# Row sums behind the second key tile, and a zero-mean output weight in a fused decoder layer

## What was changed

In cross attention the row sums of the pair before are issued behind the second key tile of the weighted values instead of the first, and so is the wait for the fourth exponential. In the prologue, VectorE subtracts from each row of the output weight its mean over the 256 outputs, and from the output bias its mean; the residual has a mean of zero from the first norm, so the sum that enters the middle norm has it too. The middle norm's tile sum, mean matmul and deviation are dropped, and its tile `y2` is double-buffered and read directly. ScalarE's loop of the feed-forward phase takes two batches a turn.

```diff
@@ -89,7 +89,7 @@
         c["wfc"] = sb(whole, "wfc", [P, DK, HID], F32)
         c["tern"] = sb(whole, "tern", [P, HK, D], BF16)
         c["pscale"] = sb(whole, "pscale", [P, DK], F32)
-        c["y2"] = sb(whole, "y2_c", [P, DK, T], F32)
+        c["y2"] = sb(whole, "y2_c", [P, 2, DK, T], F32)
         ps = whole.enter_context(nc.psum_tensor("ps", [P, 8, T], F32))
         with ExitStack() as attention:
 
...
@@ -659,6 +660,7 @@
     st_ps, exp_out, pv_ps, pvc_out, acc_out = sem("st_ps"), sem("exp_out"), sem("pv_ps"), sem("pvc_out"), sem("acc_out")
     den_ps, log_out, recip0_out = sem("den_ps"), sem("log_out"), sem("recip0_out")
     wo_in, wo_split, next_in = sem("wo_in"), sem("wo_split"), sem("next_in")
+    wo_centred, bo_ps, bo_centred = sem("wo_centred"), sem("bo_ps"), sem("bo_centred")
...
@@ -860,7 +862,7 @@
                 queries_hi(g, g)
             values_out(0, True)
             shift_row(0)
-            act.wait_ge(wo_in, 16)
+            act.wait_ge(wo_centred, 2)
             act.activation(wo_hi[:], wo, ACT.Copy).then_inc(wo_split, 1)
             act.wait_ge(wo_split, 2)
             batch(0, True, False)
@@ -943,7 +945,7 @@
                 for m in range(DK):
                     dve.wait_ge(o_ps, DK * (2 * b + half) + m + 1)
                     if half == 0:
-                        dve.scalar_tensor_tensor(out=y2[:, m], in0=OUT[m], scalar=c["bo"][:, m:m + 1],
+                        dve.scalar_tensor_tensor(out=y2[:, m], in0=OUT[m], scalar=bo[:, m:m + 1],
                                                  in1=x_res[:, m], op0=ALU.add, op1=ALU.add).then_inc(o_out, 1)
                     else:
                         dve.tensor_tensor(y2[:, m], OUT[m], y2[:, m], ALU.add).then_inc(o_out, 1)
@@ -979,6 +981,14 @@
             for g in range(2):
                 keys_lo(g, g)
                 queries_lo(g, g)
+            dve.wait_ge(wo_in, 16)
+            dve.tensor_reduce(wo_sum[:], wo, AX.X, ALU.add).then_inc(wo_centred, 1)
+            dve.wait_ge(wo_centred, 1)
+            dve.scalar_tensor_tensor(out=wo, in0=wo_sum[:].rearrange("p (k o) -> p k o", o=1).to_broadcast([P, PAIRS, D]),
+                                     scalar=-1.0 / D, in1=wo, op0=ALU.mult, op1=ALU.add).then_inc(wo_centred, 1)
+            dve.wait_ge(bo_ps, 1)
+            dve.tensor_tensor(bo[:], c["bo"][:], ps[:, 3, 0:1].to_broadcast([P, DK]), ALU.subtract).then_inc(bo_centred, 1)
+            dve.wait_ge(bo_centred, 1)
             dve.wait_ge(consts, 2)
             negated_maxima(0, 0, 0)
             dve.wait_ge(wo_split, 1)
@@ -1117,11 +1127,11 @@
                     if nxt:
                         pe.wait_ge(nm_out, 8 * g + 12)
                         max_scores(g + 1, pn, 3)
-                    weighted_values(g, p, (0,))
+                    weighted_values(g, p, (0, 1))
                     pe.wait_ge(exp_out, 4 * g + 4)
                     if not head:
                         sums(g - 1, (p + 1) % 2)
-                    weighted_values(g, p, (1, 2, 3))
+                    weighted_values(g, p, (2, 3))
                     if nxt:
                         maxima_to_row(g + 1)
                     if nxt2:
...
@@ -1142,8 +1152,12 @@
                 if g:
                     pe.wait_ge(q_lo_out, g)
                 queries(0, g, g)
+            for m in range(DK):
+                mm = pe.matmul(ps[:, 3, 0:1], c["mean_w"][:], c["bo"][:, m:m + 1], start=(m == 0), stop=(m == DK - 1))
+            mm.then_inc(bo_ps, 1)
             values(0)
             pe.wait_ge(v_out, 8)
+            pe.wait_ge(bo_centred, 1)
             pe.wait_ge(q_lo_out, 2)
...
             def load(b):
-                sp.dma_start(y2[:], batch_cols(y2_dram, b)).then_inc(y_in, 16)
+                sp.dma_start(y2[:, b % 2], batch_cols(y2_dram, b)).then_inc(y_in[b % 2], 16)
 
             def store(b):
                 sp.wait_ge(x3_out, b + 1)
                 sp.dma_start(batch_cols(out, b), x3[:]).then_inc(stored, 16)
 
-            sp.wait_ge(dev2_out, 1)
             load(1)
-            sp.wait_ge(dev2_out, 2)
-            load(2)
-            with sp.Fori(3, B) as b:
-                sp.wait_ge(dev2_out, b)
+            for b in range(2, B):
+                sp.wait_ge(x2_out, b - 1)
                 load(b)
-                store(b - 3)
-            for b in (B - 3, B - 2, B - 1):
+                if b > 3:
+                    store(b - 4)
+            for b in range(B - 4, B):
                 store(b)
             sp.wait_ge(stored, 16 * B)
 
...
         def _(act):
-            def norm_square(dev, sq, dev_out, sq_out, sum_out, b, first):
-                act.wait_ge(dev_out, b + 1)
-                if not first:
-                    act.wait_ge(sum_out, b)
-                act.activation(sq[:], dev[:], ACT.Square).then_inc(sq_out, 1)
+            def norm2_square(b, par):
+                if par:
+                    act.wait_ge(y_in[1], 8 * (b - 1) + 16)
+                elif not (isinstance(b, int) and b == 0):
+                    act.wait_ge(y_in[0], 8 * b)
+                if not (isinstance(b, int) and b == 0):
+                    act.wait_ge(sq2_sum_out, b)
+                act.activation(sq2[:], y2[:, par], ACT.Square).then_inc(sq2_out, 1)
 
...
@@ -1300,13 +1314,15 @@
             act.preload_act_table_set("natural_log_exp_and_others")
             for k in range(DK):
                 act.activation(w_hi[:, k], c["wfc"][:, k], ACT.Copy).then_inc(w_round, 1)
-            norm_square(dev2, sq2, dev2_out, sq2_out, sq2_sum_out, 0, True)
+            norm2_square(0, 0)
             norm2_root(0, True)
-            batch(0, True, False, False)
-            batch(1, False, True, False)
-            with act.Fori(2, B - 1) as b:
-                batch(b, False, False, False)
-            batch(B - 1, False, False, True)
+            batch(0, 0, True, False, False)
+            batch(1, 1, False, True, False)
+            with act.Fori(2, B - 3, 2) as i:
+                batch(i, 0, False, False, False)
+                batch(i + 1, 1, False, False, False)
+            batch(B - 2, 0, False, False, False)
+            batch(B - 1, 1, False, False, True)
             norm3_root(B - 1, False)
 
         @block.vector
...
                 dve.tensor_tensor(total[:], tiles[:, 0], tiles[:, 1], ALU.add).then_inc(total_out, 1)
-
-            def sum_y2(b, first):
-                if not first:
-                    dve.wait_ge(y_in, 16 * b)
-                add_tiles(y2_sum, y2, y2_sum_out, mean2_ps, b, first)
 
             def sum_y3(b, first):
...
-
-            def deviate2(b, first):
-                dve.wait_ge(mean2_ps, b + 1)
-                if not first:
-                    dve.wait_ge(x2_out, b)
-                dve.tensor_tensor(dev2[:], y2[:], both(STAT2_T), ALU.subtract).then_inc(dev2_out, 1)
 
             def inverse_root(norm, est_out, rs_out, b):
 
@@ -1357,7 +1362,7 @@
                 inverse_root((STAT2, est2, inv2, rs2), est2_out, rs2_out, b)
                 if not (isinstance(b, int) and b < 2):
                     dve.wait_ge(y3_out, 2 * b - 2)
-                dve.scalar_tensor_tensor(out=x2[:, par], in0=dev2[:], scalar=-0.5, in1=both(rs2), op0=ALU.mult,
+                dve.scalar_tensor_tensor(out=x2[:, par], in0=y2[:, par], scalar=-0.5, in1=both(rs2), op0=ALU.mult,
                                          op1=ALU.mult).then_inc(x2_out, 1)
                 dve.wait_ge(x2_out, b + 1)
...
@@ -1417,8 +1420,6 @@
                     hidden_lo(b, i)
                 if not last:
                     normalise2(b + 1, 1 - par, False)
-                if not (last or next_last):
-                    sum_y2(b + 2, False)
                 if not first:
                     normalise3(b - 1, second)
 
...
 
-            sum_y2(0, True)
-            deviate2(0, True)
             weights_lo(0)
             sum_squares2(0, True)
             weights_lo(1)
             normalise2(0, 0, True)
-            sum_y2(1, False)
             batch(0, 0, True, False, False)
...
@@ -1448,14 +1446,10 @@
 
         @block.tensor
         def _(pe):
-            def mean2(b, first):
-                pe.wait_ge(y2_sum_out, b + 1)
+            def var2(b, first):
+                pe.wait_ge(sq2_sum_out, b + 1)
                 if not first:
                     pe.wait_ge(rs2_out, 2 * b)
-                pe.matmul(STAT2, c["mean_w"][:], y2_sum[:], start=True, stop=True).then_inc(mean2_ps, 1)
-
-            def var2(b):
-                pe.wait_ge(sq2_sum_out, b + 1)
                 pe.matmul(STAT2, c["mean_w"][:], sq2_sum[:], start=True, stop=True).then_inc(var2_ps, 1)
 
...
@@ -1489,8 +1483,6 @@
             def batch(b, par, first, second, last):
                 for i in (0, 1):
                     hidden(b, par, i, first)
-                if not last:
-                    mean2(b + 1, False)
                 for i in (2, 3):
                     hidden(b, par, i, first)
                 if not first:
```

(33 more changed lines are left out.)

## What the kernel has to compute

```python
def _layernorm(x, axis=-1, eps=1e-05):
    m = jnp.mean(x, axis=axis, keepdims=True)
    v = jnp.var(x, axis=axis, keepdims=True)
    return (x - m) / jnp.sqrt(v + eps)
...
# cross attention, 16 heads of 64
qw = (q_in @ Wq + bq).reshape(B, M, HEADS, QSIZE)
kw = (k_in @ Wk + bk).reshape(B, N, HEADS, QSIZE)
vw = (v_in @ Wv + bv).reshape(B, N, HEADS, KSIZE)
a = jnp.einsum('bmhd,bnhd->bhmn', qw, kw) / jnp.sqrt(jnp.float32(QSIZE))
a = jnp.where(key_mask[:, None, None, :], a, -jnp.inf)
a = jax.nn.softmax(a, axis=-1)
o = jnp.einsum('bhmn,bnhd->bmhd', a, vw).reshape(B, M, HEADS * KSIZE)
return o @ Wo + bo
...
# feed-forward: hidden 1024, squared relu, ternary weights
h = _bitlinear(x, w_fc) + gate * (x @ v.T @ fast_b.T @ u.T)
r = jnp.maximum(h, 0.0)
return _bitlinear(r * r, w_proj)
...
x = _layernorm(x + _L0_attn_ref(...))
x = _layernorm(x + _L0_xattn_ref(x, ctx_1024, ctx_1024, mask_BxS2_bf1, ...))
x = _layernorm(x + _L0_ffn_ref(x, ...))
```

## Where the time went without the edit

| | |
|---|---|
| median of 3 executions | 1464.99 us (1464.03 to 1467.11) |
| profiled execution, its own time | 1464.29 us |
| its span | 1462.5 us |
| mean granted TensorE clock | 0.976 of full speed |
| PE busy | 1364.8 us (93%) |
| DVE busy | 961.9 us (66%) |
| ACT busy | 807.1 us (55%) |
| POOL busy | 618.5 us (42%) |

### One profiled run, no edit

One profiled execution on the slowest core, in us unless ns is written; L12 is line 12 of the kernel. 1 busy time (PEld: TensorE's weight loads), 2 busy tenths in 40 slices (PEclk: granted clock), 3 DMA queues, 4 the chain that ended last, 5 costly groups with the idle time before them and its releaser, 6 DMA issues. The chain is left out here.

```text
span 1462.5 us, 20833 instructions
## 1 busy us (share of the span) xinstructions
PE 1364.8 (93%) x7068; PEld 881.2 (60%) x7068; DVE 961.9 (66%) x1819; ACT 807.1 (55%) x1062; POOL 618.5 (42%) x312
## 2 busy tenths in 40 slices
PE   6999759999999999999999999999999995799985
PEld 5777545557566565756656575665656553566663
DVE  5678636674765667466566746656674664699896
ACT  2334436664666556566655756665575654465653
POOL 3512004562544546255454725545472553343422
PEclk9999979999999999999999999999999998899997
DMA  5211120000100100010010000001001000011101
GB/s 183 85 58 58 58 90 1 1 1 8 54 0 1 59 0 0 15 44 0 0 59 0 0 25 34 0 0 59 0 0 41 4 1 24 19 44 43 44 15 43
DMA packets 25533, 42.84 MB, mean 29 GB/s; under 512 B 3440, under 2 KB 7936, under 8 KB 25488
## 3 DMA queue, kind: packets, MB, share of 16 engines
q1 hardware_dynamic: 24672, 39.10, 7.9%
q0 software_dynamic: 816, 3.15, 0.6%
HBM read 29.66 MB, written 12.58 MB: 29 GB/s over the span
## 5 line engine op out<-in xcount | busy, mean ns | idle before, releaser
L905 DVE CUSTOM_DVE_ANT_0 junk<-ps,mask 128x512 bf16<-128x512 f32 x512 | 319.9, 687 | 102.1 <-PE ps L1029 100.7
L727 POOL TENSOR_TENSOR acc<-prob 128x1024 f32<-128x1024 f32 x64 | 153.3, 2395 | 501.0 <-ACT prob L771 501.0
L771 ACT ACTIVATE prob<-ps,mcol 128x1024 f32<-128x1024 f32 x256 | 281.5, 1117 | 135.1 <-PE ps L1023 129.2
L730 POOL TENSOR_TENSOR acc<-acc,prob 128x1024 f32<-128x1024 f32 x128 | 304.1, 2376 | 11.5
L1044 PE MATMUL ps<-prob,v_b 128*64 128x512 f32 x1024 | 245.0, 599 | 0.0
L1044 PEld LDWEIGHTS ps<-prob,v_b 128*64 128x64 f32 x1024 | 69.2, 136 | 131.5 <-issue 107.6
L1242 POOL TENSOR_TENSOR relu<-relu 128x512 f32<-128x512 f32 x64 | 76.3, 1199 | 124.1 <-ACT relu L1280 121.7
L910 DVE TENSOR_TENSOR ps<-ps,recip 128x512 f32<-128x512 f32 x64 | 44.8, 699 | 116.6 <-ACT recip L786 116.5
L1021 PE MATMUL ps<-q_hi,k_hi 64*128 64x512 f32 x512 | 115.5, 445 | 3.1 <-ACT shift L798 1.6
L1029 PE MATMUL ps<-k_hi,q_hi 64*128 64x512 f32 x512 | 102.4, 393 | 2.7 <-DVE nmx L905 2.1
L1023 PE MATMUL ps<-shift,ones_r 64*128 64x512 f32 x512 | 102.0, 391 | 0.0
(11 more groups left out here) (204 smaller groups left out, 2896.8 us busy)
## 6 DMA issues: line engine op xcount, KB each, us to landing
x_in<-in_xT SPq DMA_DIRECT2D x8, 512.0 KB, 3.7
x_scratch<-x_a SPq DMA_DIRECT2D x8, 512.0 KB, 2.8
raw<-x_scratch SPq DMA_DIRECT2D x8, 512.0 KB, 5.0
raw<-in_cT SPq DMA_DIRECT2D x8, 512.0 KB, 5.8
x_res<-x_scratch SPq DMA_DIRECT2D x8, 512.0 KB, 4.5
y_scratch<-y SPq DMA_DIRECT2D x8, 512.0 KB, 3.2
y_c<-y_scratch SPq DMA_DIRECT2D x8, 512.0 KB, 3.7
outT<-x SPq DMA_DIRECT2D x8, 512.0 KB, 2.8
```

The lines of the kernel that those rows point to most:

```text
L727: pool.tensor_tensor(total, prob[:, 0], prob[:, 1], ALU.add).then_inc(acc_out, 1)
L730: pool.tensor_tensor(total, total, prob[:, kt], ALU.add).then_inc(acc_out, 1)
L771: act.activation(prob[:, i].rearrange("p h t -> p (h t)"), SCORE[i % 2].rearrange("p h t -> p (h t)"), ACT.Exp, scale=SCALE, bias=mcol[:, ...
L905: dve.tensor_tensor_reduce(junk[:, t % 2, h], SMAX[t % 2][:, h], mask[:], -1.0, -LOWEST, ALU.add, ALU.min, nmx[:, t, h * DH:h * DH + 1]).t ...
```

## Expected

Bound taken as TensorE in attention, TensorE and VectorE together in feed-forward. Sum: 1465 - 9 + 1 - 6 - 7 - 1 - 1 = 1442 us, range 1429 to 1454.

## Timing with the edit

Faster: a run takes 1.6% less time than it did.

| | before | after |
|---|---|---|
| median | 1465.64 us (1464.03 to 1467.11, 4 runs) | 1441.66 us (1441.24 to 1443.42, 4 runs) |
| ratio | | 0.984, 95% interval 0.9826 to 0.9854 |
| span of the profiled execution | 1462.5 us | 1439.9 us |
| PE busy | 1364.8 us (93%) | 1343.1 us (93%) |
| DVE busy | 961.9 us (66%) | 956.8 us (66%) |

A forecast was written before the change was run, and what follows sets the result against it.

The forecast's parts named there:

- 14 us on the feed-forward batches: Feed-forward phase: statistics matmul off TensorE's path -6 us, shorter wait for the last norm's squares' sum -7, other short waits -1.
- The second key tile fills the wait: Attention: with two tiles ahead, the fourth exponential's wait ends before TensorE arrives; about 0.15 us in each of 63 pairs, -9 us.
- Two microseconds of slack take in the later denominators: Attention: denominators come some 0.7 us later; about 2 us of slack before the key scores needing their bank absorbs this.
- The dropped matmul was on TensorE's path, -6 us: Feed-forward: the middle norm's two-pass statistics matmul, about 0.9 us, lies on TensorE's path; 7 x 0.9 = -6 us.
- The wait for the third norm's sum goes, -7 us: Feed-forward: TensorE's 7.9 us wait for the last norm's squares' sum mostly goes, VectorE coming up to 1.9 us sooner.
- The small terms: Prologue: centring the output weight, 0 to +2 us, say +1; feed-forward start: sum, mean and deviation leave a chain, -1 us.
- The forecast's way to the other side: Attention: later denominators pass 0.7 us into every pair, +44 us against feed-forward's -15, about 1494 us; slower by over 0.2%: 0.04.

## Review

### Why the total was right, and which steps were not

The forecast was 1442 us, the measured time 1441.66 us. That the sum met it so closely is luck, since errors cancelled: it put 9 us on the attention's pairs, which gave 11.9, and 14 us on the feed-forward batches, 6 of them by a step that gave nothing, and these gave 9.6.

**Main cause.** Two independent gains. First, TensorE no longer stands behind the fourth exponential before the row sums: 0.26 us per steady pair, 11.9 us over 62 pairs in the trace. With the order of the sums alone the kernel took 1456.2 us against 1466.0, and its pairs took 961.4 us against 974.0. Second, in the feed-forward phase the middle norm's square no longer waits for a deviation, and VectorE loses two instructions: 25.16 us a batch became 23.70. With both of these put back, and the matmul of the middle norm's mean left out, a batch took 25.11 us again and the kernel 1452.7 us.

**"The second key tile fills the wait": right, its size too small.** 0.15 us per pair was forecast, read from the modelled end of a group (1.08 us) less a guessed overlap. The distance between starts gives 0.26 us (less, mostly 0.15 to 0.23 us, in the first and the last batch): 2.03 us for a tile and the sums before, 2.63 us for two tiles and the sums after, 0.86 us for a tile in the stream.

**"Two microseconds of slack take in the later denominators": true of seven pairs in eight.** The slack was read from one pair, up to one consumer, the bank. In the sixth pair of each batch but the last ScalarE also rounds the next context between the keys and the queries, and there the delay reaches TensorE by another way. The timeline of such a pair before:

```profile
815.72 1.05 ACT L826 ACTIVATE bc_hi<-raw 128x1024 fp32r<-128x1024 f32 x1
...
816.43 0.50 PE L1021 MATMUL ps<-q_hi,k_hi 64*128 64x512 f32 x2
...
816.66 0.68 ACT L806 ACTIVATE q_hi<-ps,bq 128x512 fp32r<-128x512 f32 x1
...
817.46 0.44 PE L1029 MATMUL ps<-k_hi,q_hi 64*128 64x512 f32 x2
```

and after:

```profile
809.50 1.06 ACT L828 ACTIVATE bc_hi<-raw 128x1024 fp32r<-128x1024 f32 x1
...
809.73 0.49 PE L1031 MATMUL ps<-q_hi,k_hi 64*128 64x512 f32 x2
...
810.45 0.69 ACT L808 ACTIVATE q_hi<-ps,bq 128x512 fp32r<-128x512 f32 x1
...
811.19 0.50 PE L1039 MATMUL ps<-k_hi,q_hi 64*128 64x512 f32 x2 [0.28 <-ACT q_hi L808]
```

Before, the max scores (the last row, the matmuls from which VectorE takes the next pair's maxima) start 0.12 us after `q_hi` (the high part of the queries) ends (817.34), 1.03 us behind the pair's first score matmul (816.43); after, they wait for `q_hi` until 811.14 and start 1.46 us behind it (809.73). The row matmuls (which turn a pair's maxima into a row, one group per pair) then lie 0.2 us further from the last ones than before, where in the other pairs they lie some 0.25 us closer: over seven such pairs some 3 us of the gain are lost. At the end of the phase, where no key and query matmuls lie between two pairs, the late denominators cost 0.7 us more: the last pair's second key tile starts 3.42 us behind the row matmuls instead of 2.72.

**"The dropped matmul was on TensorE's path, -6 us": wrong.** With the deviation, the tile sum and the square's wait put back and only this matmul missing, a batch took 25.11 us against 25.16 in the kernel before: it was worth 0.05 us. With a matmul of the same shape put back into the kernel after, seven times, the kernel took 1441.4 us, as without it. TensorE waited about 1.1 us a batch behind it for the squares' sum, and that wait vanished instead. What releases the next batch's first hidden matmul is the end of VectorE's chain (`cx_lo`, the low part of its input; TensorE waits some 0.4 us for it in every steady batch, before and after), and VectorE is idle only 0.5 us of 23.7.

**"The wait for the third norm's sum goes, -7 us": half of it went, and another wait took its place.** It fell from 1.13 us a batch (the 7.9 us of the forecast were those of seven batches, not of six and a half) to 0.55, and the wait for the middle norm's sum rose from 0.55 to 1.1 us. The forecast took 1.9 us less work as 1.9 us sooner. The trace shows an exchange: 1.9 us of VectorE's instructions removed, 2.0 us added to the length of the others, and 1.6 us of its idle time gone. The early square let ScalarE, and so GpSimd, go on with the fourth hidden tile sooner, which emptied VectorE's waits, and put GpSimd's products beside VectorE's tile sums and square, which stretched them (692 to 1467 ns, 1212 to 2057 ns). With half of GpSimd's product left out the same VectorE instructions took 19.5 us a batch instead of 23.2 and the kernel 1428.8 us. With the square only made to wait again, and no work added, the same sum and square of VectorE were back at 692 and 1212 ns and its wait for GpSimd at 1 us a batch, while the batch kept its length (23.75 us).

The Trainium skill has this rule on its page "SBUF — State Buffer", section "Who interferes with whom": a VectorE instruction with two inputs in SBUF (the on-chip memory of the tiles) contends with a GpSimd instruction that reads SBUF, and one with at most one SBUF input, outside the 2-port performance modes, does not. The trace agrees: the sum of two SBUF tiles that starts 0.07 us behind a product of 1.04 us takes 1.52 us instead of 0.69, while a deviation with one operand in PSUM (the banks that TensorE writes) keeps its 1.21 us in the middle of GpSimd's work, as in this timeline of the kernel before:

```profile
1357.82 4.64 POOL L1242 TENSOR_TENSOR relu<-relu 128x512 f32<-128x512 f32 x4 [3.41 <-ACT relu L1280]
...
1360.48 1.21 DVE L1387 TENSOR_TENSOR dev<-y,ps 128x1024 f32<-128x1024 f32 x1
```

The delay goes the other way too. In the kernel before, a product of GpSimd that starts 0.54 us into a VectorE instruction with two SBUF inputs takes 1.58 us instead of 1.04:

```profile
1374.46 1.23 DVE L1393 SCALAR_TENSOR_TENSOR x<-dev,rs 128x1024 f32<-128x1024 f32 x1
...
1375.00 1.58 POOL L1242 TENSOR_TENSOR relu<-relu 128x512 f32<-128x512 f32 x1 [11.09 <-ACT relu L1280]
```

**How the parts add.** Steady batch, us:

| | square early | square waits |
|---|---|---|
| VectorE's deviation and sum gone | 23.70 (the kernel after) | 23.75 |
| VectorE's deviation and sum there | 24.19 | 25.11 (25.16 with the matmul: the kernel before) |

In the upper row the square waits for the low part of the second hidden tile, in the lower one for the deviation right behind it, so the two waits are not quite the same. Dropping the work alone gives 1.36 us, dropping the wait alone 0.92 us, and both 1.41 us, not 2.3: most of what the second one frees is given back as longer instructions. Taken away second, the wait gives 0.05 us and the work 0.49. In whole times (1441.7, 1444.6, 1448.1 and 1452.7 us) the two pieces come closer to adding up: 8.1 us for the work alone, 4.6 for the wait alone, 11.0 for both. But the whole times also hold the scatter of what lies ahead: the first hidden matmul starts between 1238.0 and 1241.9 us in the six traces that have both the new order and the centred weight. For the kernel with VectorE's work back, whose trace is of an execution 3.8 us quicker than its others, it stays open where those 3.8 us lay.

**The small terms.** For the prologue +1 us was forecast. The two VectorE passes over the weight ran during the first values' matmuls, and the stretch up to the row matmuls of the second pair was 0.7 us longer. But with the old prologue and only the order of the sums changed it was 1.5 us longer, so a cost of the prologue is not shown. From its table load to the first hidden matmul the feed-forward phase took 16.7 us before and 14.0 after, -2.7 us where -1 was forecast, since sum, mean matmul (2.08 us there, at a mean granted clock of 0.53 over 1235 to 1240 us, mostly the level of 1.2 GHz) and deviation stood in a row.

**The forecast's way to the other side** (the later denominators pass 0.7 us of delay into every pair) did not happen, except in part in the pair and at the end named above.

### What to carry to other kernels

Take the value of a dropped instruction from the engine whose idle time is shortest in that stage, and ask what the others will do with the earlier start: here work removed from a nearly full VectorE came back as longer instructions, because GpSimd had moved beside them. Measure a pipeline gap from start to start of the same shape, not from modelled ends. Look for slack in the pair that carries extra work, not in a typical one. And an instruction that stands on the profile's chain of what ended last need not be worth its time: the dropped matmul stood there with 0.86 us a batch in the kernel before, and was worth 0.05 us.

### What the runs showed that was not expected

- VectorE's busy time rose from 23.05 to 23.18 us a batch with 1.9 us of its instructions removed: its busy time holds the time in which it is blocked. With half of GpSimd's work left out the same instructions kept it busy 19.48 us.
- A matmul added on TensorE shortened a batch from 23.70 to 23.08 us, with `h_lo` (the low part of a hidden tile, on VectorE) at 785 ns instead of 995; the whole time stayed the same.
- 1.9 us of VectorE's instructions put back into the kernel after made a batch of the profiled execution only 0.5 us longer: VectorE's others became shorter (`h_lo` 995 to 889 ns), and GpSimd's products longer (1245 to 1441 ns).
- The place at which the granted clock goes down at the end of the attention phase moved between executions. In five of the seven traces with the new order it was down within the last pair (granted clock 0.72 over 1199 to 1205 us in each of them), and in the kernel after and one other it was 1.00 in that stretch. With the order of the sums alone, a trace of the first kind, the clock was 0.63 over 1200 to 1204 us, with matmuls 0.43 us apart instead of 0.23. From the row matmuls to the estimate of the denominators it took 11.2 us there and 9.8 us in the kernel after. From the last row matmuls to the first hidden matmul the kernels with the centred weight took 43.7 to 44.1 us in the four traces of the first kind and 42.7 us in the two of the other.
